# The second layer's weights of each routed tile: a SyncE transfer into a ring of four in place of a VectorE copy into a ring of two

**Profile.** One profiled execution on the slowest core, in us unless ns is written; L12 is line 12 of the kernel. 1 busy time (PEld: TensorE's weight loads), 2 busy tenths in 40 slices (PEclk: granted clock), 3 DMA queues, 4 the chain that ended last, 5 costly groups with the idle time before them and its releaser, 6 DMA issues.

```text
span 219.0 us, 5102 instructions
## 1 busy us (share of the span) xinstructions
PE 168.0 (77%) x1347; PEld 122.7 (56%) x1347; DVE 146.1 (67%) x603; ACT 112.5 (51%) x297; POOL 124.4 (57%) x169
## 2 busy tenths in 40 slices
PE   0542736677589999999408999999999999998700
PEld 0211634554254555444208999999999999984300
DVE  2999999999985635994306765666666667530392
ACT  2280533567335643545102777777777777765200
POOL 3435268665568867787730266566556556664250
PEclk9999995589979999999955999999999999999965
DMA  6939990010022210123113222222222222000863
GB/s 198 348 95 290 371 366 31 24 30 24 1 63 73 73 50 27 49 64 108 61 40 69 51 70 62 60 68 60 60 72 48 63 61 60 26 26 12 279 196 96
DMA packets 22409, 20.97 MB, mean 96 GB/s; under 512 B 3039, under 2 KB 17635, under 8 KB 22395
## 3 DMA queue, kind: packets, MB, share of 16 engines
q1 hardware_dynamic: 19680, 15.81, 23.8%
q0 software_dynamic: 2272, 4.24, 5.9%
q10 hardware_dynamic: 442, 0.76, 1.0%
HBM read 13.85 MB, written 6.35 MB: 92 GB/s over the span
## 4 chain that ended last, share of the span: by engine, by line
PE 42%; POOL 21%; issue 13%; DVE 13%; DMA 7%; SPq 1%; ACT 0%; DVEq 0%; POOLq 0%
POOL expert_rows L404 12%; PE psY L1194 10%; PE psG L1194 9%; POOL gd L369 3%; DMA w_raw<-expert_results 3%; PE psU L1181 2%; PE psU L1179 2%; PE psU L1180 2%; PE psY L1091 2%; POOL rstd L375 2%; POOL rows L380 2%; DVE stats L650 1%; PE psY L1191 1%; PE psG L1191 1%; DMA fst<-in_first 1%
## 5 line engine op out<-in xcount | busy, mean ns | idle before, releaser
L457 POOL DMA_INDIRECT expert_results<-pq,to_row x39 | 39.5, 1014 | 34.3 <-DVE tags L942 13.8
L404 POOL DMA_INDIRECT expert_rows<-rows,pos x32 | 34.4, 1074 | 10.5 <-issue 8.5
L525 ACT ACTIVATE hs<-psU,par 128x512 f32<-128x512 f32 x32 | 21.8, 687 | 22.8 <-PE psU L1079 22.8
L586 ACT ACTIVATE hs<-psU,b_now 128x128 f32<-128x128 f32 x80 | 22.8, 368 | 16.4 <-PE psU L1181 16.4
L948 DVE COPY gs<-w1hl 128x1024 f16 x39 | 17.6, 450 | 9.9 <-issue 9.9
L1194 PE MATMUL psY<-gd,hs 128*128 128x128 f32 x160 | 23.2, 288 | 0.0
L1091 PE MATMUL psY<-hs,w_raw 128*128 128x512 f32 x42 | 22.0, 614 | 0.0
L1194 PE MATMUL psG<-gd,hs 128*128 128x128 f32 x152 | 22.0, 288 | 0.0
L1194 PEld LDWEIGHTS psY<-gd,hs 128*128 128x128 f32 x160 | 19.4, 191 | 1.3
L1194 PEld LDWEIGHTS psG<-gd,hs 128*128 128x128 f32 x152 | 18.4, 191 | 1.3
L940 DVE COPY xgT<-psT 128x256 f16<-128x256 f16 x20 | 5.8, 291 | 17.8 <-PE psT L1165 17.8
(11 more groups left out here) (210 smaller groups left out, 464.9 us busy)
## 6 DMA issues: line engine op xcount, KB each, us to landing
w_raw<-in_w SPq DMA_DIRECT2D x20, 256.0 KB, 6.8
xg<-expert_rows SPq DMA_DIRECT2D x39, 65.0 KB, 1.8
mtab<-modulation SPq DMA_DIRECT2D x8, 256.0 KB, 5.8
x_sb<-in_x SPq DMA_DIRECT2D x4, 256.0 KB, 5.5
rows<-rows SPq DMA_DIRECT2D x8, 128.0 KB, 2.2
w_raw<-expert_results SPq DMA_DIRECT2D x4, 256.0 KB, 4.9
w_raw<-expert_results SPq DMA_DIRECT2D x2, 512.0 KB, 5.2
expert_results<-pq,to_row POOLq DMA_INDIRECT x39, 2.2
```

The costliest lines, as they stand in the source:

```text
L404: g.indirect_dma_start(rows_dram, bass.IndirectOffsetOnAxis(ap=pos[:, n:n + 1], axis=0), rows[:, i, k, :], None).then_inc(s_sent, 16)
L457: g.indirect_dma_start(back_dram, bass.IndirectOffsetOnAxis(ap=to_row[:, n:n + 1], axis=0), yg[:, n, :], None, bounds_check=T * TOPK - 1, ...
L525: s.activation(hs[:, u % 4, :], sharedU[u % 2][:], ACT.Gelu, bias=p_("b1")[:, r:r + 1], scale=1.0 / WSCALE).then_inc(act_done, 1)
L586: last = s.activation(hs[:, n, ch * P:ch * P + P], routedU[n][:, ch * P:ch * P + P], ACT.Gelu, bias=b1_now[:, n, ch:ch + 1], scale=1.0 / W ...
```

**Starting point.**

| what | value |
|---|---|
| median of 3 runs | 221.73 us (221.45 to 223.62) |
| span of the profiled execution, first to last instruction | 219.0 us |
| TensorE busy | 168.0 us, 77% |
| VectorE busy | 146.1 us, 67% |
| ScalarE busy | 112.5 us, 51% |
| GpSimd busy | 124.4 us, 57% |
| mean granted clock of TensorE | 0.916 |

**Reference program.**

```python
sh = gelu(einsum('td,sdh->sth', xf, sW1) + sb1)
shared = (einsum('sth,shd->std', sh, sW2) + sb2).mean(axis=0)
gates = xf @ rW + rb
topk_vals, topk_idx = top_k(gates, 2)
topk_probs = softmax(topk_vals)
w = sum(topk_probs * onehot(topk_idx))
h = gelu(einsum('td,edh->eth', xf, W1) + b1)
y = einsum('eth,ehd->etd', h, W2) + b2
x = x + gb * (shared + einsum('te,etd->td', w, y))
```

**Patch.** SyncE gets a function `fetch_second`, which moves one expert's second layer (128 partitions of 2 KB) from one SBUF tile to another; it is issued in the step after the tile's row fetch, when the first layer of the tile before it is done. The tile `w2_now` has four places and memory of its own; it lay in `gd`. VectorE still copies the bias `b2_now`. SyncE loads the table of experts beside the table of first rows in each turn of the loop, and TensorE's second layer waits for the transfer's semaphore.

```diff
--- before.py
+++ after.py
@@ -154,7 +154,7 @@
         yg = pq[:].rearrange("p s k t -> p (s k t)")[:, 0:UNROLL * D].rearrange("p (n d) -> p n d", n=UNROLL)
 
         w1_now = gs[:].rearrange("p s k t -> p (s k t)").bitcast(F16).rearrange("p (n h) -> p n h", n=2)
-        w2_now = gd[:].rearrange("p s k t -> p s (k t)")
+        w2_now = sb("w2_now", [P, UNROLL, H])
         b1_now, b2_now = sb("b1_now", [P, UNROLL, HC]), sb("b2_now", [2, UNROLL, D], F16)
 
         back = w1_raw[:].rearrange("p e h -> p (e h)")[:, 0:NT * TOPK * D].rearrange("p (i k d) -> p i k d", i=NT, k=TOPK)
@@ -196,6 +196,7 @@
         s_sent, s_zero = sem("s_sent"), sem("s_zero")
         s_xg = [sem(f"s_xg{n}") for n in range(UNROLL)]
         s_yg = [sem(f"s_yg{n}") for n in range(UNROLL)]
+        s_w2 = [sem(f"s_w2_{n}") for n in range(UNROLL)]
         r_turned, r_num, r_xgT, r_up, r_act, r_down, r_y, r_row, r_seen, r_first, r_bias, r_second = (
             sem(n) for n in ("r_turned", "r_num", "r_xgT", "r_up", "r_act", "r_down", "r_y", "r_row", "r_seen",
                              "r_first", "r_bias", "r_second"))
@@ -300,6 +301,15 @@
             for e in range(NE):
                 end = sp.value_load(end_i[0:1, e:e + 1], min_val=e * RG, max_val=e * RG + T)
                 sp.dma_start(rows_dram[bass.ds(end, P), :], empty[:]).then_inc(s_zero, 16)
+            def fetch_second(t, k, e):
+                n = k % UNROLL
+                if from_tile(t, k, UNROLL):
+
+                    sp.wait_ge(r_up, t + k)
+                sp.dma_start(w2_now[:, n, :], w2_raw[:, bass.ds(e + NS, 1), :].rearrange("p o h -> p (o h)")).then_inc(s_w2[n], 16)
+
+            for e in range(NX):
+                sp.wait_ge(s_w[e], 32)
             sp.wait_ge(s_zero, 16 * (NE + 1))
             sp.wait_ge(s_sent, 16 * NT * TOPK)
 
@@ -311,7 +321,16 @@
                     sp.wait_ge(r_num, t + (k + 1 - UNROLL))
                 sp.dma_start(xg[:, n, :], rows_dram[bass.ds(first_rows[k], P), :]).then_inc(s_xg[n], 16)
 
-            tile_steps(sp, fetch, lambda t: load(mybir.EngineType.SP, tile_i[0:1, bass.ds(t, UNROLL)], UNROLL, NE * RG))
+            def fetch_both(t, k, tables):
+                fetch(t, k, tables[0])
+                if inside(t, k - 1):
+                    fetch_second(t, k - 1, tables[1][k])
+
+            def tables_from(t):
+                return (load(mybir.EngineType.SP, tile_i[0:1, bass.ds(t, UNROLL)], UNROLL, NE * RG),
+                        load(mybir.EngineType.SP, expert_i[0:1, bass.ds(t, UNROLL + 2)], UNROLL + 2, NE - 1))
+
+            tile_steps(sp, fetch_both, tables_from)
             bv = back_dram.rearrange("(i p k) d -> p i k d", p=P, k=TOPK)
             ov = out.rearrange("(i p) d -> p i d", p=P)
             for n in range(UNROLL):
@@ -952,10 +971,9 @@
 
             def take_second(t, k, e):
                 n = k % UNROLL
-                if from_tile(t, k, 2):
-                    dve.wait_ge(r_down, t + (k - 1))
-                v.tensor_copy(b2_now[:, n, :], b2s[:, bass.ds(e * D, D)])
-                v.tensor_copy(w2_now[:, n % 2, :], w2_raw[:, bass.ds(e + NS, 1), :]).then_inc(r_second, 1)
+                if from_tile(t, k, UNROLL):
+                    dve.wait_ge(r_down, t + (k + 1 - UNROLL))
+                v.tensor_copy(b2_now[:, n, :], b2s[:, bass.ds(e * D, D)]).then_inc(r_second, 1)
 
             def routed(t, k, experts):
 
@@ -1185,13 +1203,14 @@
                 n = k % UNROLL
                 pe.wait_ge(r_act, t + (k + 1))
                 pe.wait_ge(r_second, t + (k + 1))
+                pe.wait_ge(s_w2[n], uses(t, k) + 16)
                 if from_tile(t, k, 2):
                     pe.wait_ge(r_y, t + (k - 1))
                 o = routedY[n % 2][:, 0:D]
                 mm(o, unscale16[:], b2_now[:, n, :], start=True, stop=False)
                 for ch in range(HC):
                     c128 = slice(ch * P, ch * P + P)
-                    last = mm(o, hs[:, n, c128], w2_now[:, n % 2, c128], start=False, stop=ch == HC - 1)
+                    last = mm(o, hs[:, n, c128], w2_now[:, n, c128], start=False, stop=ch == HC - 1)
                 last.then_inc(r_down, 1)
 
             def routed(t, k, _):
```

**Forecast.** The prediction took TensorE to bound the routed loop, at 2.03 us a tile. To 221.7 us it added 0.9 us for the loop's turns and 0.3 us at the start: 222.9 us, range 221.0 to 229.0 us.

**After the run.** The edit cost 6.4% of the run time.

The kernel got slower: 236.24 us median (235.24 to 237.57, 4 runs) against 221.59 us (221.42 to 223.62, 4 runs), a ratio of 1.064 with a 95% interval of 1.058 to 1.070. The profiled execution took 236.54 us, with a span of 234.7 us against 219.0 us before.

A forecast was written before the change was run, and what follows sets the result against it.

The forecast's parts named there:

- No gain from the 39 copies of VectorE, since TensorE is the bound.: Routed loop: removing 39 VectorE copies of 0.42 us, 16.4 us busy, gains nothing, as none lies in the chain of waits.
- The row fetch has about 3.28 us, since it now waits for the first layer of the tile three before.: SyncE in the loop: from that layer's end at 165.69 to the turn needing the rows at 168.97, about 3.28 us.
- Within a turn the path takes about 2.8 us and fits.: SyncE, per tile: issue, row fetch landing and bytes ahead take about 2.8 us, fitting about 3.28 us without much room.
- 0.33 us for an issue: SyncE, in the path to the rows: issuing a transfer holds SyncE 0.33 us.
- 0.45 us for the bytes ahead: Row fetch in the loop: the half not hidden of an estimated 0.9 us for 256 KB ahead of it.
- The 0.9 us for 256 KB ahead: Row fetch in the loop: 256 KB ahead may cost an estimated 0.9 us more, half hidden; 128 KB over 65 KB cost 0.4.
- At the turns of the loop the second table and the branch take 0.6 to 1 us and cost 0.1 us each.: SyncE at nine loop turns: table load and branch, 0.6 to 1 us, use up the room; 0.1 us each, about 0.9 us.
- At the start the second table costs 0.3 us.: Before the first row fetch, on the chain: the second table load costs another 0.3 us, as the first does.
- The strongest other way: a row fetch late at each tile, half of it paid, 229 us.: Loop: rows 0.35 us late per tile, 0.17 us paid times 37, about 229 us; slower by over 1% had chance 0.38.

**Why the prediction was wrong.**

The forecast was 222.9 us, near no change, with a range of 221 to 229 us; measured were 236.24 us against 221.59 us.

The main cause: the row fetch of the next tile now stands behind a wait for TensorE and behind SyncE's own work, and at each turn of the loop this path is longer than the time that TensorE leaves. From the end of a first layer to the rows' arrival it took 4.55 us (weight transfer issued 0.49, two table loads 0.30 and 1.05, row fetch 1.81, the rest branch, address arithmetic and semaphores), and TensorE would have wanted the rows after 3.26 us. The stall came back every turn and made it 1.59 us longer on average, 12.7 us over 8 turns. With only the order changed, so that the row fetch is one period of 2.03 us further ahead and as many transfers, loads and waits stay, the kernel took 224.43 us (1.013 of the kernel before, 1.008 to 1.017), and TensorE was busy 58.94 of 59.00 us in a stretch where it had been busy 50.68.

Point by point:

- *No gain from the 39 copies of VectorE, since TensorE is the bound.* Right: VectorE was busy 11.5 us less, and the kernel with the stall nearly gone, 224.43 us, is no faster than the one before.
- *The row fetch has about 3.28 us, since it now waits for the first layer of the tile three before.* Right: 3.26 us in the trace. The coupling was seen as it is. The Trainium skill states its ground on the page "DMA: Bandwidth & Descriptors", section "Anatomy of one DMA — SWDGE (gpsimd) path": a semaphore wait happens on the issuing sequencer, before dispatch. The trace agrees, although SyncE's transfers are of another kind than that section's: the weight transfer was issued at 159.63 and the row fetch behind it at 162.20, after the wait had passed at 159.52.
- *Within a turn the path takes about 2.8 us and fits.* Right in its result: for a tile inside a turn the row fetch was issued 0.84 us after the end of the first layer (157.46 to 158.30), which with a landing in 1.8 us makes 2.65 us, and the tiles inside a turn follow at 2.03 us with no wait for rows but one of 0.41 us. The terms as written, 0.33 us for an issue, 1.8 us of landing and 0.45 us for the bytes ahead, make 2.6 us, or 2.9 us with a second issue. The 0.9 us for 256 KB ahead does not follow from its rows either, as 63 KB more cost 0.4 us there; the row fetch landed in a median of 1.8 us as before, so this term was near nothing, while the wait, the issue and the address arithmetic took 0.84 us and not 0.33. That the total came out so near is luck: two errors cancel.
- *At the turns of the loop the second table and the branch take 0.6 to 1 us and cost 0.1 us each.* This is the step that failed. From the end of the weight transfer's issue (160.12) to the row fetch (162.20) it took 2.08 us, where inside a turn it takes 0.19 us (158.11 to 158.30): the turn adds 1.9 us, not 0.6 to 1. Some 0.6 us of it fit into the room that was left, and the rest makes the rows 1.29 us late and the turn 1.59 us longer on average, where 0.1 us had been allowed. Even by its own terms, 2.8 + 0.6 to 1 us against 3.28 us, the rows would have been up to 0.5 us late; the sum took the low end. The first table's load (0.30 us), which now stands in the path too, was in no term, and the second was taken, at the start at least, to be as long, 0.3 us; it took 1.06 us, being one of six entries and running beside the weight transfers. With four entries the load took 0.57 us and the kernel 231.12 us; with a quarter of the bytes 0.73 us and 232.19 us. The issue of the weight transfer was put at 0.33 us, the price of a row fetch, and took 0.49.
- *At the start the second table costs 0.3 us.* Too small: the load took 0.74 us, and up to the first tile of the loop that waits for rows 2.35 us were lost. 0.66 us of that had gone by before the tables were loaded, in work that the change doesn't touch; and the row fetch of that tile took 3.4 us to land instead of 1.8. The kernel before has a slow one at about the same place, 3.1 us for a fetch issued after 120 us, but TensorE didn't wait for it, as fetches ran further ahead there. Why it is slow was not tried.
- *The strongest other way: a row fetch late at each tile, half of it paid, 229 us.* Its mechanism, rows that are late because SyncE goes in step with TensorE, is the one that acted, but nearly only at the turns of the loop, where 1.59 us were paid and not 0.17.

What is left open: with the row fetch ahead, 1.3% remain. In its trace the first tile is turned 0.6 us later than in the kernel before (116.27 against 115.68), behind the second table's load of 0.74 us; the twelfth tile 1.65 us later (138.19 against 136.54); and the last tile's second layer starts 2.4 us later (198.83 against 196.45). So most of it lies ahead of the loop and in its first two turns, and some 0.1 us a turn is still paid after them, where a path of 5.33 us slightly exceeds the 5.29 us that cover it. It wasn't separated further.

**What to carry to other kernels.**

Where transfers are issued in program order, a queue that has run ahead of the compute engine loses its lead as soon as one transfer in that order waits for the engine: here everything behind the wait had 3.26 us, about one and a half periods of a tile, although the ring held four tiles. Add up the path from that wait to the use, at the turn of a loop above all, where branch and table loads stand in it (1.9 us here), and compare it with what the bound engine leaves. Where such a wait is needed, issue the urgent fetch one step further ahead of it; here this took no transfer, wait or load more and gave back 5.1 of 6.4 points.

**What was not expected of the hardware.**

The time of a table load on SyncE, of one instruction each, differed with its number of entries and with the traffic beside it. Of the table of experts, four entries took 0.31 us ahead of the loop, with no weight transfer in flight, and 0.57 us beside transfers of 256 KB; six took 0.74 us ahead of the loop, 0.73 us beside transfers of 64 KB and 1.06 us beside those of 256 KB. The four entries of the table of first rows took 0.30 us in every turn, although they are loaded right after the issue of a weight transfer. The traffic in 40 slices of 159.5 to 163 us fits this: in the kernel after next to nothing moves while they are loaded (160.50 to 160.80), and some 374 GB/s during the first 0.5 us of the load from the table of experts, which begins at 160.90. The first line is the kernel after, the second the one with the row fetch moved ahead:

```profile
GB/s 154 274 320 476 240 47 0 0 0 0 0 0 0 0 140 351 374 374 374 398 374 374 211 24 0 0 468 281 0 0 0 0 0 0 0 0 0 0 0 0
...
GB/s 171 206 219 419 407 276 53 0 0 0 0 0 0 0 211 398 374 374 374 374 374 421 94 0 0 421 281 47 0 0 0 0 0 0 0 0 0 0 0 0
```

That the transfers slow the load is shown by the run with a quarter of the bytes; through which port or queue is not. With the row fetch moved ahead the load of six entries took 1.57 us (median) beside nearly the same traffic, so traffic alone doesn't account for that. In that kernel the load also begins one entry earlier in the table; whether that is the cause was not tried. The Trainium skill, page "DMA: Bandwidth & Descriptors", section "Latency and other measured facts", puts a floor of about 600 ns under a `tensor_load`; the 0.30 us for four entries lie under it, and the measurement decides.
